# Expert loop: tiles turned once in float32, and split into high and low parts as they leave PSUM

### What is the reference?

```python
def _L0_ffn_ref(x, norm_w, gate_w, gate_b, w1, b1, w2, b2):
    ...
    logits = t @ gate_w.T + gate_b
    vals, idx = jax.lax.top_k(logits, TOP_K)            # TOP_K = 4
    gates_k = jax.nn.softmax(vals, axis=-1)
    G = jnp.zeros((M, E), x.dtype).at[jnp.arange(M)[:, None], idx].set(gates_k)
    h = jnp.einsum('mh,eoh->emo', t, w1) + b1[:, None, :]
    a = jnp.minimum(h[..., ::2], LIMIT)
    b = jnp.clip(h[..., 1::2], -LIMIT, LIMIT)
    act = a * jax.nn.sigmoid(ALPHA * a) * (b + 1.0)
    y = jnp.einsum('emi,edi->emd', act, w2) + b2[:, None, :]
    delta = jnp.einsum('me,emd->md', G, y)
    return x + delta.reshape(B, S, H)
x = x + jnp.tanh(g_xattn[0]) * _L0_xattn_ref(_layernorm(x, axis=-1), ctx_2048, ctx_2048)
x = x + jnp.tanh(g_ffn[0]) * _L0_ffn_ref(_layernorm(x, axis=-1), L0_ffn_norm_w, ...)
```

### What does the change do?

Gathered rows and activations are turned as they are, with the float32 identity (four transposes). ScalarE copies the turned tile out of PSUM as hi, and VectorE subtracts hi from the same PSUM tile to make lo. The hi and lo tiles ahead of the turn are gone, with their semaphores. VectorE's subtraction for the hidden tile of the block before stands behind up_m, the one for the next rows behind the addition of the bias to up_b. GpSimd issues the gather ahead of the add, for block g+2 instead of g+3, when TensorE has turned the rows of before.

```diff
-        ps_x_hi, ps_x_lo = ps[2][:].bitcast(F32R), ps[3][:].bitcast(F32R)
-        ps_h_hi, ps_h_lo = ps[4][:].bitcast(F32R), ps[5][:].bitcast(F32R)
+        ps_x, ps_h = ps[2], ps[4]
...
 GpSimd
-                read = 1 if isinstance(g, int) and g == 2 else g
-                pool.wait_ge(xs_hi_ready, read)
-                pool.wait_ge(xs_lo_ready, read)
+                pool.wait_ge(xt_mm, 1 if isinstance(g, int) and g == 2 else g)
...
                 if before is not None:
+                    gather(g + 2)
                     add_rows(before)
-                gather(g + 3)
...
 ScalarE
-            def rows_hi(g):
-                act.wait_ge(gathered, DMA * (max(g, 1) + 1 if isinstance(g, int) else g + 1))
-                wait_past(act, xt_mm, g)
-                act.activation(xs_hi[:], rows_of(g)[:], ACT.Copy).then_inc(xs_hi_ready, 1)
-
             def rows_turned(g):
                 act.wait_ge(xt_mm, g + 1)
                 wait_past(act, b_mm, g)
-                act.activation(xt_hi[:].rearrange("p k t -> p (k t)"), ps_x_hi, ACT.Copy)
-                act.activation(xt_lo[:].rearrange("p k t -> p (k t)"), ps_x_lo, ACT.Copy).then_inc(xt_ready, 1)
+                act.activation(xt_hi[:].rearrange("p k t -> p (k t)"), ps_x[:], ACT.Copy).then_inc(xt_hi_ready, 1)
...
             def hidden_turned(g):
                 act.wait_ge(ht_mm, g + 1)
-                act.activation(ht_hi[:].rearrange("p k t -> p (k t)"), ps_h_hi, ACT.Copy)
-                act.activation(ht_lo[:].rearrange("p k t -> p (k t)"), ps_h_lo, ACT.Copy).then_inc(ht_ready, 1)
+                act.activation(ht_hi[:].rearrange("p k t -> p (k t)"), ps_h[:], ACT.Copy).then_inc(ht_hi_ready, 1)
...
                 rows_turned(g + 1)
-                act.wait_ge(hid_ready, g + 1)
-                act.activation(hid_hi[:], hid[:], ACT.Copy).then_inc(hid_hi_ready, 1)
-                rows_hi(g + 2)
...
 VectorE
             def rows_lo(g):
-                dve.wait_ge(xs_hi_ready, g + 1)
-                dve.tensor_tensor(xs_lo[:], rows_of(g)[:], xs_hi[:].bitcast(F32), ALU.subtract).then_inc(xs_lo_ready, 1)
+                dve.wait_ge(xt_hi_ready, g + 1)
+                dve.tensor_tensor(xt_lo[:].rearrange("p k t -> p (k t)"), ps_x[:],
+                                  xt_hi[:].rearrange("p k t -> p (k t)").bitcast(F32), ALU.subtract
+                                  ).then_inc(xt_ready, 1)
+
+            def hidden_lo(g):
+                dve.wait_ge(ht_hi_ready, g + 1)
+                dve.tensor_tensor(ht_lo[:].rearrange("p k t -> p (k t)"), ps_h[:],
+                                  ht_hi[:].rearrange("p k t -> p (k t)").bitcast(F32), ALU.subtract
+                                  ).then_inc(ht_ready, 1)
...
                 dve.tensor_scalar(up_m[:], up_a[:], LIMIT, None, ALU.min).then_inc(m_ready, 1)
+                if before is not None:
+                    hidden_lo(before)
                 split_some(e, parity, share, 0, SHARE - 1)
                 dve.wait_ge(b_mm, g + 1)
                 link(dve.tensor_tensor(up_b[:], ps_b[:], bias[:, parity, I:2 * I], ALU.add))
+                rows_lo(g + 1)
...
                     out_rows(before, 1 - parity if first else parity)
-                dve.wait_ge(hid_hi_ready, g + 1)
-                dve.tensor_tensor(hid_lo[:], hid[:], hid_hi[:].bitcast(F32), ALU.subtract).then_inc(hid_lo_ready, 1)
-                rows_lo(g + 2)
...
 TensorE
-            def turn(dst_hi, dst_lo, src_hi, src_lo):
-                for dst, src in ((dst_hi, src_hi), (dst_lo, src_lo)):
-                    for k in range(KT):
-                        c = slice(k * P, (k + 1) * P)
-                        ins = pe.transpose(dst[:, c], src[:, c], ident_r[:])
+            def turn(dst, src):
+                for k in range(KT):
+                    c = slice(k * P, (k + 1) * P)
+                    ins = pe.transpose(dst[:, c], src[:, c], ident[:])
                 return ins

             def turn_rows(g):
-                pe.wait_ge(xs_hi_ready, g + 1)
-                pe.wait_ge(xs_lo_ready, g + 1)
+                pe.wait_ge(gathered, DMA * (max(g, 1) + 1 if isinstance(g, int) else g + 1))
                 wait_past(pe, xt_ready, g)
-                turn(ps_x_hi, ps_x_lo, xs_hi, xs_lo).then_inc(xt_mm, 1)
+                turn(ps_x, rows_of(g)).then_inc(xt_mm, 1)

             def turn_hidden(g):
-                pe.wait_ge(hid_hi_ready, g + 1)
-                pe.wait_ge(hid_lo_ready, g + 1)
+                pe.wait_ge(hid_ready, g + 1)
                 pe.wait_ge(ht_ready, g + 1)
-                turn(ps_h_hi, ps_h_lo, hid_hi, hid_lo).then_inc(ht_mm, 1)
+                turn(ps_h, hid).then_inc(ht_mm, 1)
```

More of the change, by code:

```diff
@@ L109, in gated_attention_moe @@
         xg_second = sb("xg_second", [P, H])
-        xs_hi = sb("xs_hi", [P, H], F32R)
-        xs_lo = sb("xs_lo", [P, H], F32R)
         xt_hi = sb("xt_hi", [P, KT, P], F32R)
@@ L119, in gated_attention_moe @@
         hid = sb("hid", [P, I])
-        hid_hi = sb("hid_hi", [P, I], F32R)
-        hid_lo = sb("hid_lo", [P, I], F32R)
         ht_hi = sb("ht_hi", [P, KT, P], F32R)
@@ L227, in gated_attention_moe @@
         gathered = sem("gathered")
-        xs_hi_ready, xs_lo_ready = sem("xs_hi_ready"), sem("xs_lo_ready")
-        xt_mm, xt_ready = sem("xt_mm"), sem("xt_ready")
+        xt_mm, xt_hi_ready, xt_ready = sem("xt_mm"), sem("xt_hi_ready"), sem("xt_ready")
         a_mm, b_mm, b_read = sem("a_mm"), sem("b_mm"), sem("b_read")
         m_ready, sg_ready, hid_ready = sem("m_ready"), sem("sg_ready"), sem("hid_ready")
-        hid_hi_ready, hid_lo_ready = sem("hid_hi_ready"), sem("hid_lo_ready")
-        ht_mm, ht_ready = sem("ht_mm"), sem("ht_ready")
+        ht_mm, ht_hi_ready, ht_ready = sem("ht_mm"), sem("ht_hi_ready"), sem("ht_ready")
         y_mm, y_ready, yo_ready = sem("y_mm"), sem("y_ready"), sem("yo_ready")
@@ L510, in _ @@
             pool.wait_ge(added, DMA * (last + 2))
-            pool.wait_ge(gathered, DMA * (last + 4))
+            pool.wait_ge(gathered, DMA * (last + 3))
         @block_.scalar
@@ L621, in rows_turned @@
                 wait_past(act, b_mm, g)
-                act.activation(xt_hi[:].rearrange("p k t -> p (k t)"), ps_x_hi, ACT.Copy)
-                act.activation(xt_lo[:].rearrange("p k t -> p (k t)"), ps_x_lo, ACT.Copy).then_inc(xt_ready, 1)
+                act.activation(xt_hi[:].rearrange("p k t -> p (k t)"), ps_x[:], ACT.Copy).then_inc(xt_hi_ready, 1)
             act.sem_inc(ht_ready, 1)
             act.sem_inc(yo_ready, 1)
-            rows_hi(0)
             rows_turned(0)
-            rows_hi(1)
             def hidden_turned(g):
                 act.wait_ge(ht_mm, g + 1)
-                act.activation(ht_hi[:].rearrange("p k t -> p (k t)"), ps_h_hi, ACT.Copy)
-                act.activation(ht_lo[:].rearrange("p k t -> p (k t)"), ps_h_lo, ACT.Copy).then_inc(ht_ready, 1)
+                act.activation(ht_hi[:].rearrange("p k t -> p (k t)"), ps_h[:], ACT.Copy).then_inc(ht_hi_ready, 1)
             def scale_rows(g):
@@ L951, in block @@
                 own.next_round(start_b if before is None else dve.snap(g * links_b + start_b))
-                if before is None:
-                    rows_lo(1)
                 if first:
@@ L978, in _ @@
             last = over_experts(dve, block, alone)
+            hidden_lo(last)
             out_rows(last, (E - 1) % 2)
```

### What does the profiler show before the change?

The page is one execution under the profiler, slowest core; times in us unless marked ns, Lnnn a source line. Parts: engine busy times, 40 slices in busy tenths (PEclk is TensorE's granted clock), DMA queues, the critical chain, the costliest instruction groups (busy, mean ns, idle before and its releaser), DMA issues.

```text
span 941.6 us, 16918 instructions
## 1 busy us (share of the span) xinstructions
PE 887.5 (94%) x4411; PEld 689.9 (73%) x4412; DVE 647.2 (69%) x1317; ACT 528.5 (56%) x934; POOL 337.3 (36%) x458
## 2 busy tenths in 40 slices
PE   6999995779999999999999999999999999999994
PEld 2555544567878778888877878888888888888883
DVE  4576777567776767676867867676776767685652
ACT  4575674156555656556656655555655556564442
POOL 0035436623333332433323323424333342433342
PEclk9999996779999999999999999999999999999997
DMA  6445652265664556454646746464543646433232
GB/s 202 135 143 171 212 179 90 63 239 141 184 160 119 160 119 189 77 157 111 182 100 190 199 101 187 87 189 78 156 113 68 188 88 189 81 86 59 54 52 49
DMA packets 50004, 125.91 MB, mean 134 GB/s; under 512 B 8000, under 2 KB 12096, under 8 KB 49984
## 3 DMA queue, kind: packets, MB, share of 16 engines
q1 hardware_dynamic: 30752, 85.25, 28.0%
q0 software_dynamic: 19232, 40.45, 22.0%
HBM read 96.51 MB, written 29.16 MB: 133 GB/s over the span
## 4 chain that ended last, share of the span: by engine, by line
PE 47%; DMA 19%; issue 11%; POOL 7%; DVE 6%; ACT 5%; POOLq 2%; DVEq 1%; ACTq 0%; SPq 0%
PE bank L1094 33%; DMA xg<-t_rows,gather_idx 16%; PE bank L1073 5%; PE bank L1006 4%; POOL gather_idx L453 3%; PE bank L996 3%; POOL list_rows L425 3%; ACT y_out L640 2%; POOLq L437 1%; DVE w_lo_even L835 1%; DMA list_rows<-entry,place 1%; PE bank L1024 1%; DMA x_sb<-in_x 1%; ACT xs_hi L617 1%; POOL out_rows L473 1%
## 5 line engine op out<-in xcount | busy, mean ns | idle before, releaser
L473 POOL DMA_INDIRECT out_rows<-y_out,add_idx x75 | 121.9, 1626 | 241.6 <-ACT y_out L640 226.3
L911 DVE TENSOR_TENSOR xs_lo<-xg,xs_hi 128x512 fp32r<-128x512 f32 x76 | 52.5, 690 | 113.2 <-ACT xs_hi L617 113.0
L1094 PE MATMUL bank<-w_hi_even,xt_hi 128*128 128x512 f32 x312 | 127.1, 407 | 2.5 <-ACT xt_lo L623 2.5
L1094 PE MATMUL bank<-w_hi_even,xt_lo 128*128 128x512 f32 x312 | 123.4, 396 | 0.0
L1094 PE MATMUL bank<-w_lo_even,xt_hi 128*128 128x512 f32 x312 | 122.6, 393 | 0.0
L617 ACT ACTIVATE xs_hi<-xg 128x512 fp32r<-128x512 f32 x76 | 47.7, 627 | 128.8 <-DMA xg<-t_rows,gather_idx 128.1
L1094 PE MATMUL bank<-w_hi_odd,xt_hi 128*128 128x512 f32 x288 | 115.6, 401 | 0.1
L1094 PE MATMUL bank<-w_hi_odd,xt_lo 128*128 128x512 f32 x288 | 112.9, 392 | 0.0
L1094 PE MATMUL bank<-w_lo_odd,xt_hi 128*128 128x512 f32 x288 | 112.3, 390 | 0.0
L659 ACT ACTIVATE hid_hi<-hid 128x512 fp32r<-128x512 f32 x75 | 47.4, 632 | 110.5 <-DVE hid L967 110.5
L459 POOL DMA_INDIRECT xg<-t_rows,gather_idx x76 | 84.9, 1117 | 63.9 <-POOL gather_idx L453 62.1
(11 more groups left out here) (162 smaller groups left out, 2059.3 us busy)
## 6 DMA issues: line engine op xcount, KB each, us to landing
raw<-in_w SPq DMA_DIRECT2D x96, 512.0 KB, 5.6
bias<-in_b SPq DMA_DIRECT2D x16, 768.0 KB, 4.5
k_sb<-in_ctx SPq DMA_DIRECT2D x8, 512.0 KB, 4.0
v_sb<-in_ctx_t SPq DMA_DIRECT2D x8, 512.0 KB, 4.0
t_rows<-t_sb SPq DMA_DIRECT2D x8, 512.0 KB, 4.7
out_rows<-base SPq DMA_DIRECT2D x8, 512.0 KB
x_sb<-in_x SPq DMA_DIRECT2D x7, 512.0 KB, 4.1
xg<-t_rows,gather_idx POOLq DMA_INDIRECT x76, 4.0
```

The source lines that it names most:

```text
L473: pool.indirect_dma_start(out=out, out_offset=bass.IndirectOffsetOnAxis(ap=add_idx[:], axis=0), in_=y_out[:], in_offset=None, compute_op=A ...
L911: dve.tensor_tensor(xs_lo[:], rows_of(g)[:], xs_hi[:].bitcast(F32), ALU.subtract).then_inc(xs_lo_ready, 1)
L1094: ins = pe.matmul(dst[:], lhs[:, k, :], rhs[:, c], start=n == 0, stop=n == 3 * KT - 1)
```

### What were the times without the change?

| what | value |
|---|---|
| time, median of 3 runs | 948.44 us (947.45 to 952.89) |
| span of the profiled execution | 941.6 us |
| PE busy | 887.5 us, 94% |
| DVE busy | 647.2 us, 69% |
| ACT busy | 528.5 us, 56% |
| POOL busy | 337.3 us, 36% |

### Did it help?

The kernel now needs 3.5% less time.

The changed kernel takes 917.37 us (median of 4 runs, 914.46 to 921.12) against 949.53 us for the kernel before (median of 4 runs, 947.45 to 952.89): a ratio of 0.9647, 95% interval 0.9609 to 0.9685, about 32 us. The traced execution took 916.25 us, its span is 914.3 us.

What follows compares the result with a forecast made beforehand. The prediction took TensorE to bound the expert loop: 948.4 us less 28.7 us from shorter turns plus 1.5 us of new stalls gave 921 us, range 909 to 937 us.

Steps and rivals of the forecast that it cites:

- TensorE is the limit and only its own work moves the end, as long as no helper becomes late: Expert loop, 300 to 925 us: TensorE waits only 4.5 us in 625, so only shortening its own work helps.
- a turn gets shorter by 0.19 us, 28.7 us in all: TensorE's turns: from 0.63 us to about 0.44 us each, over 76 turns of rows and 75 of activations.
- The step that failed: TensorE's turns: eight float32 transposes of the attention stage take 0.87 us, so four take about 0.44 us.
- the weakest step: TensorE after a turn: the first matmul was assumed to start as promptly behind float32 as behind the rounded type.
- 1 to 2 us of new stalls come from VectorE's queue: Expert loop: VectorE's subtractions now wait for ScalarE's copy and read PSUM; 1 to 2 us of stalls allowed in all.
- the start and the tail move by less than 0.5 us: Kernel's start and tail, outside the expert loop: each was to move by less than 0.5 us.
- The way to the other side: Some 45 weight-splitting blocks: ordered waits stretch VectorE's 8.4 us to about 10.25 us, giving 964 us; slower 0.06.

### Why was the prediction right: TensorE's own time, with two terms off in opposite directions?

**The main cause.** TensorE does the expert loop almost without a break, so its own work sets the time. Each block of 128 tokens has two turns between products. A turn of eight float32r transposes takes 0.63 us from its first transpose to the next matmul, a turn of four float32 ones 0.35 us. The shortest block went from 9.64 to 9.12 us, and 75 x 0.52 = 39 us; 6 us of it were given back in longer blocks. That leaves 33 us in the loop (747.4 to 714.5 us, with a second trace of the kernel before), and 32 us were measured. With the activations alone turned the old way the shortest block was 9.37 us, half way back, and the kernel took 929.1 us; with every turn made twice it was 9.94 us and the kernel took 959.8 us. The shorter turns bring this only where the other engines' order of work lets them: in the old order, turns of only 0.30 us brought 3 us, as the next paragraph shows.

**That TensorE is the limit and only its own work moves the end, as long as no helper becomes late.** Right for this change. With four idle copies per block put back on ScalarE the kernel took 919.8 us against 917.4 us: the relief of ScalarE's work is not the gain. The condition on the helpers carries much of it. The kernel before with turns of four float32r transposes, which leaves the low parts out of the computation and keeps the order of work, had blocks as short as 8.94 us and still took 946.6 us, since TensorE waited 41.3 us for ScalarE, where it had waited 4.8 us. There the copy that makes the high part of the gathered rows waits for the gather's DMA, and the scaled output, the add and the next gather follow it in a ring of 8.56 us, longer where weights are split. With the output scaled ahead of that copy, nothing else, it took 915.2 us and the wait was 5.2 us. The changed kernel opens this ring in two places: ScalarE no longer waits for the gather, as it makes the high part only when the turned tile leaves PSUM (TensorE waits for the gather instead, and finds it landed), and GpSimd issues the gather ahead of the add. Which of the two is needed was not tried apart.

**That a turn gets shorter by 0.19 us, 28.7 us in all.** The mechanism was right, the size too small: 0.28 us, and 39 us over the loop. The step that failed halved the 0.87 us of eight float32 transposes in the attention stage. That stretch holds seven spacings of 0.109 us and 0.11 us more up to the next matmul; a turn of four has three spacings and only some 0.03 us more. The worry that the first matmul behind float32 would start late, called the weakest step, was unfounded: that matmul starts some 0.03 us after the last transpose, and the second follows it by 0.32 us, as behind float32r (0.31 us).

**That 1 to 2 us of new stalls come from VectorE's queue.** Right in kind, too small: the excess of longer blocks grew by 6 us. As the profile counts, TensorE's waits in the loop went from 5.6 to 12.1 us, 6.7 us of them for the low part of the activations and 5.4 us for that of the rows. The rows' subtraction was to end about a microsecond before the next product needs it; TensorE waited for it 15 times. These low parts are now made behind ScalarE's copy, in VectorE's queue between additions and weight pieces. The two errors, 10 us too little gained and about 5 us too little given back, have opposite signs, so it is in part luck that the 921 us forecast lay 4 us from the 917.4 us measured. Its start, 948.4 us, was the median of three runs; with the fourth the kernel before is at 949.5 us.

**That the start and the tail move by less than 0.5 us.** Not contradicted, and the start is not fine enough to tell. The first trace of the kernel before had a first stage 10 us shorter than the changed kernel's; a second trace of the same kernel had 177.75 us for it against 176.55 us. From the start of the last turn of rows to the end it is 23.6 us before (948.8 - 925.2) and 23.2 us after (914.3 - 891.1).

**The way to the other side**, blocks of 10.25 us wherever weights are split, did not happen: past the first two blocks only eight take longer than that.

**Where the excess lies.** Of the 30.5 us of excess in the changed kernel, 7.3 us are in the first two blocks, where TensorE waits 6.9 us once (7.3 us before). By the starts of the records, the other 73 blocks have 23.2 us, of which 10.1 us are lateness of the first matmul that needs the activations' low part and 11.0 us of the first two that need the rows'. So nearly all of it is waiting for the two low parts. In the second trace of the kernel before the same 73 blocks have 16.7 us. Seven of the 73 take 10.8 to 10.9 us and all have one chain; here are ScalarE, VectorE and TensorE in the first of them:

```profile
248.68 0.72 ACT L622 ACTIVATE y_out<-y_sb,add_gate 128x512 f32<-128x512 f32 x1 [6.38 <-POOL add_gate L460]
249.31 1.13 ACT L510 ACTIVATE w_hi_even<-raw 128x512 fp32r<-128x512 f32 x2
250.35 0.57 ACT L616 ACTIVATE ht_hi<-bank 128x512 fp32r<-128x512 f32 x1
250.96 0.69 DVE L896 TENSOR_TENSOR ht_lo<-bank,ht_hi 128x512 fp32r<-128x512 f32 x1 [2.62 <-ACT ht_hi L616]
250.19 0.60 PE L1058 MATMUL bank<-ident,xg 128*128 128x128 f32 x4
251.70 0.50 PE L1077 MATMUL bank<-w_hi_odd,ht_hi 128*128 128x512 f32 x1 [0.91 <-DVE ht_lo L896]
```

ScalarE stands 6.38 us in front of the scaled output until GpSimd has set up the add, then splits weights, and only then copies the turned activations; the matmul starts 1.51 us after the transposes instead of 0.35 us.

What stays open: whether another place for the scaled output in ScalarE's queue, or for the low parts in VectorE's, would win this time back wasn't tried.

### What carries over to other kernels?

Where TensorE never rests, count what it does per block by the starts of its records, and cut that; turning once and splitting on the way out of PSUM halved the number of transposes here. Then look for rings through in-order queues that wait on a DMA: one that is just short enough today can take back nearly all of the gain when the block gets shorter (here 3 us were left of 34), and moving one step in a queue can free it. Doubling or cutting a piece of work changes the slack of all others too, so the price of the work times its count was more than what the time did: 61.5 us of added work cost 42 us. And one trace of the kernel before is one sample: a stage that nobody changed differed by 11 us between two of them.

### What did the runs show of the hardware?

A turn of eight 128x128 float32 transposes took TensorE 0.79 us and one of four 0.35 us, so four more cost 0.11 us each; with float32r eight took 0.63 us and four 0.30 us, so four more cost 0.08 us each. So float32 is about 1.3 times as dear, and four float32 transposes beat eight float32r ones. The Trainium skill's page "FP8 and Floating Point Precision", section "TensorE Precision Notes", gives true FP32 four passes through the array; for transposes this trace doesn't show a factor of four. Its page "TensorE: Matmul & The Clock Gate", section "Terms", says that trn2's transpose mode is 4x faster for FP32; the small factor here is in line with that, though no run here has float32 transposes without that mode.

VectorE's subtraction of a 128x512 tile took 691 ns from PSUM and 690 ns from SBUF, and ScalarE's copy 593 ns from PSUM where it took 627 ns from SBUF. So the two instructions of the split took no longer at the exit from PSUM than ahead of the turn.
